# Constant rows filled earlier, first page loads and transposes inside the dense stage, a shared half chunk with gate and up in one product, and a final stage by half batches

**Trace summary.** How to read it: one execution, slowest core, us unless ns; L and a number is a source line. 1 busy time by engine, 2 the same in 40 slices (tenths; PEclk the granted TensorE clock), 3 DMA queues, 4 the chain that set the end, 5 groups by cost and what they waited for, 6 DMA issues and landing times.

```text
span 644.5 us, 11527 instructions
## 1 busy us (share of the span) xinstructions
PE 514.5 (80%) x3524; PEld 395.3 (61%) x3524; DVE 417.2 (65%) x998; ACT 342.8 (53%) x701; POOL 335.2 (52%) x350
## 2 busy tenths in 40 slices
PE   0638699999999998878987886869999999999300
PEld 0425455556565553466776674759998999999300
DVE  5647777798879767239736631536987666665267
ACT  1241276587669468755442312636886666666204
POOL 6353471464347124225376575503667877877515
PEclk9967699999999999979997995898999999999755
DMA  6051445165153440340046332617999888876593
GB/s 261 11 163 46 137 139 164 44 186 171 35 178 129 149 130 3 97 136 0 5 143 203 112 108 85 197 57 220 248 238 185 140 140 147 138 136 98 84 365 130
DMA packets 70843, 86.34 MB, mean 134 GB/s; under 512 B 6081, under 2 KB 64001, under 8 KB 70785
## 3 DMA queue, kind: packets, MB, share of 16 engines
q1 hardware_dynamic: 54224, 64.20, 31.8%
q0 software_dynamic: 14448, 19.31, 16.9%
q10 hardware_dynamic: 2112, 2.10, 0.9%
HBM read 33.68 MB, written 39.12 MB: 113 GB/s over the span
## 4 chain that ended last, share of the span: by engine, by line
PE 31%; DVE 9%; DMA 5%; issue 4%; another core or an unknown queue 3%; ACT 2%; POOL 1%; SPq 0%; POOLq 0%; ACTq 0%; DVEq 0%
PE gate_ps L1917 11%; PE y_ps L1940 6%; PE y_ps L1882 3%; PE gate_ps L939 3%; PE up_ps L939 3%; PE m_ps L1896 2%; DMA added<-acc_dram 2%; DMA acc_dram<-yout,xin 2%; DVE hid L1657 1%; PE up_ps L1928 1%; DVE total L1750 1%; PE up_ps L1929 1%; PE y_ps L939 1%; DVE ystats L1752 1%
## 5 line engine op out<-in xcount | busy, mean ns | idle before, releaser
L1275 POOL DMA_INDIRECT acc_dram<-yout,xin x79 | 123.4, 1562 | 67.8 <-ACT yout L1403 36.6
L704 DVE TENSOR_REDUCE nmax<-a_ps 128x2 f32<-128x768 f32 (+3 forms) x88 | 96.0, 1121 | 14.4 <-PE a_ps L838 14.0
L591 ACT ACTIVATE probs<-a_ps 128x1024 f32<-128x1024 f32 (+1 forms) x96 | 81.3, 883 | 33.0 <-PE a_ps L860 28.7
L492 POOL TENSOR_SCALAR_AFFINE_SELECT probs<-probs 128x256 f32<-128x256 f32 (+1 forms) x96 | 47.3, 503 | 95.7 <-ACT probs L591 95.7
L1263 POOL DMA_INDIRECT xs_dram<-xrow,idx x64 | 64.8, 1012 | 41.5 <-issue 18.3
L1917 PE MATMUL gate_ps<-w_all,rxT_hi 128*128 x316 | 78.6, 331 | 2.5 <-DVE rxT_lo L1729 1.4
L1723 DVE TENSOR_TENSOR h<-rsilu,gate_ps 128x176 f32<-128x176 f32 x79 | 26.6, 337 | 48.1 <-ACT rsilu L1382 41.3
L1940 PE MATMUL y_ps<-w_all,hT_hi 128*128 x237 | 57.2, 310 | 0.6 <-DVE hT_lo L1734 0.5
L1917 PEld LDWEIGHTS gate_ps<-w_all,rxT_hi 128*128 128x128 f32 x316 | 53.1, 192 | 4.1 <-issue 3.6
L833 PE MATMUL a_ps<-KTt,QT 96*128 96x128 bf16 (+3 forms) x256 | 50.8, 309 | 4.5 <-DVE nmax L704 2.2
L860 PE MATMUL a_ps<-QT,KTt 99*128 99x512 bf16 (+3 forms) x256 | 49.3, 308 | 5.2 <-DMA QT<-nT 2.2
(11 more groups left out here) (289 smaller groups left out, 1387.5 us busy)
## 6 DMA issues: line engine op xcount, KB each, us to landing
xin<-xs_dram SPq DMA_DIRECT2D x79, 136.5 KB
xs_dram<-zeros SPq DMA_DIRECT2D x7, 1365.0 KB, 6.8
w_all<-in_wex_dram SPq DMA_DIRECT2D x16, 480.0 KB
QT<-parts SPq DMA_DIRECT2D x48, 128.0 KB
KTt<-parts SPq DMA_DIRECT2D x48, 128.0 KB
acc_dram<-zeros SPq DMA_DIRECT2D x6, 640.0 KB, 8.0
x_all<-in_x_dram SPq DMA_DIRECT2D x4, 512.0 KB, 7.4
acc_dram<-yst SPq DMA_DIRECT2D x4, 512.0 KB
```

The costliest lines, as they stand in the source:

```text
L492: pool.affine_select(out=pr, in_=pr, pattern=[[0, nh], [1, P]], compare_op=ALU.is_ge, fill=0.0, base=0, channel_multiplier=-1).then_inc(ma ...
L591: nc.scalar.activation(dst, src, ACT.Exp, scale=float(DH) ** -0.5).then_inc(a_act, 1)
L704: nc.vector.tensor_reduce(nmax[:, i, h:h + nh].rearrange("p (b h) -> p b h", h=hb), src, AX.X, ALU.max, negate=True).then_inc(a_dve, 1)
L1275: pool.indirect_dma_start(out=acc[a][:, :], out_offset=bass.IndirectOffsetOnAxis(ap=xin[:, p % XIN, XROW - 1:XROW].bitcast(mybir.dt.uint32 ...
```

**Starting point.**

| | us |
|---|---|
| median of 3 runs | 643.99 (642.93 to 644.51) |
| profiled execution, its own time | 646.21 |
| its span | 644.5 |

**Computes.**

```python
x = x + _layernorm(attention(_layernorm(x), Wq, Wk, Wv, Wo))      # rope, causal softmax
xn = _layernorm(x)
topk_w, topk_idx = top_k(softmax(xn @ gate_w.T), 4)               # normalised, spread to "combine"
shared = (silu(xn @ Wg.T) * (xn @ Wu.T)) @ shared_down.T          # Wg, Wu: 704 x 256 each
shared = shared * sigmoid(xn @ shared_gate_vec.T)
for e in range(16):
    acc += (silu(xn @ w_g[e].T) * (xn @ w_u[e].T)) @ w_d[e].T * combine[:, e]
x = x + _layernorm(shared + acc)
```

**Change tried.**

- The ones of KTt are written as 32 bit words that hold two bf16 ones, so that half as many elements are written. GpSimd fills buffer 0 before it computes the first roots (scales(0)) instead of after; VectorE fills buffer 1 ahead of its first statistics, instead of GpSimd in the midst of the first attention pass.
- The first page loads no longer wait for the last batch's shared result: its store is issued behind the load of page 4. The first two pages are transposed by TensorE, and split by ScalarE and VectorE, ahead of the last dense down product. ScalarE no longer waits for the stores ahead of the page loop.
- The sixth chunk puts its 64 gate columns and its 64 up columns in one product. Its hidden rows are 64; their low part is put in rows 64 to 127 of the high tile, with the down weights twice, so that two matmuls do for three.
- The final stage works on 8 half batches instead of 4 batches.

```diff
@@ -22,10 +22,12 @@
 SH = -(-SI // P)
+FHALF = SI % P
 LCOLS = KT * 2 * I + D
...
 PAGES = (B * S * K - E) // P + E
+TWO_ONES = 1.0 + 0x3F80 / 2 ** 23
 ORDER_S = [0, B - 1, 1, 2]
@@ -260,6 +262,7 @@
         ones_set = sem("ones_set")
+        late_ones_set = sem("late_ones_set")
         w_hi = sem("w_hi")
@@ -437,12 +440,12 @@
             pool.tensor_copy(ident16[:], ident[:]).then_inc(pool_const, 1)
-            scales(0)
             pool.wait_ge(pool_const, 6)
...
             pool.wait_ge(ones_set, 1)
-            pool.memset(KTt[SR:P, 0, :, :], 1.0).then_inc(ones_set, 1)
+            pool.memset(KTt[SR:P, 0, :, :].rearrange("p h s -> p (h s)").bitcast(F32), TWO_ONES).then_inc(ones_set, 1)
             pool.wait_ge(ones_set, 2)
+            scales(0)
             pool.wait_ge(ids_in_sem, 16)
@@ -464,13 +467,6 @@
                                        ALU.subtract).then_inc(low_ready, 1)
-                elif kind == "vmove" and a == 0:
-                    before = [it[0] for it in seg.items[:seg.items.index(item)]]
-                    pool.wait_ge(roped, 4 + before.count("rot"))
-                    pool.wait_ge(low_ready, 4 + before.count("mid"))
-                    pool.memset(KTt[SR:P, 1, :, :], 1.0).then_inc(ones_set, 1)
-                    pool.wait_ge(ones_set, 3)
                 elif kind in ("stat", "add"):
@@ -634,6 +630,8 @@
+            nc.vector.memset(KTt[SR:P, 1, :, :].rearrange("p h s -> p (h s)").bitcast(F32), TWO_ONES
+                             ).then_inc(late_ones_set, 1)
             statistics(0)
@@ -822,7 +820,8 @@
                             pe.wait_ge(put_in[i], 16 * SLOTS * 2 * (a + 1))
-                        pe.wait_ge(ones_set, 2 if a == 0 else 3)
+                        pe.wait_ge(ones_set, 2)
+                        pe.wait_ge(late_ones_set, 1)
                         pe.wait_ge(w_lo, 3)
...
@@ -1136,13 +1135,14 @@
-        def load_sums(eng, b, which):
-            rows = slice(b * S, (b + 1) * S)
+        def load_sums(eng, h, which):
+            tiles = slice(h * TB // 2, (h + 1) * TB // 2)
+            rows = slice(tiles.start * P, tiles.stop * P)
             for a in which:
                 to = added[:, a - 1] if a else total
-                eng.dma_start(to[:, b * TB:(b + 1) * TB, :], acc[a][rows, :].rearrange("(n p) d -> p n d", p=P)
-                              ).then_inc(total_in[b], 16)
+                eng.dma_start(to[:, tiles, :], acc[a][rows, :].rearrange("(n p) d -> p n d", p=P)
+                              ).then_inc(total_in[h], 16)
@@ -1183,7 +1183,6 @@
                 expert(k)
-            store_shared(B - 1)
@@ -1193,6 +1192,8 @@
                 sp.dma_start(xin[:, q % XIN, :], xs[q * P:(q + 1) * P, :]).then_inc(xin_in[q % XIN], 16)
+                if q == 4:
+                    store_shared(B - 1)
                 k = early + (q - 5) // 2
@@ -1205,8 +1206,8 @@
             sp.wait_ge(r_y, PAGES)
-            for b in range(B):
-                load_sums(sp, b, range(0, ACCS, 2))
+            for h in range(2 * B):
+                load_sums(sp, h, range(0, ACCS, 2 if h % 2 else 3))
             for h in range(2 * B):
...
@@ -1278,8 +1279,9 @@
-            for b in range(B):
-                root(b, y_var, mv[:, b, :, 1], y_eps, y_root, rs[:, b])
+            for n in range(2 * B):
+                tiles = slice(n * TB // 2, (n + 1) * TB // 2)
+                root(n, y_var, mv[:, tiles, 1], y_eps, y_root, rs[:, tiles])
...
@@ -1331,14 +1333,25 @@
                 act.wait_ge(gate_ready, n + 1)
-                nc.scalar.activation(silu[:, n % 2, :], gate_ps[:, n % 2, :], ACT.Silu).then_inc(silu_done, 1)
+                rows = slice(0, FHALF if n % SH == SH - 1 else P)
+                nc.scalar.activation(silu[rows, n % 2, :], gate_ps[rows, n % 2, :], ACT.Silu).then_inc(silu_done, 1)
+            def rows_high(q):
+                if q < PAGES:
+                    act.wait_ge(r_turned, q + 1)
+                    if q >= 2:
+                        act.wait_ge(r_gu, q - 1)
+                    nc.scalar.copy(xT_hi[:, q % 2], m_ps[:, q % 2, 0:D].rearrange("p (k n) -> p k n", k=KT)
+                                   ).then_inc(r_xhi, 1)
...
                 act.wait_ge(hid_done, n + 1)
-                nc.scalar.copy(hid_hi[:, n % 2, :], hid[:, n % 2, :]).then_inc(hid_hi_done, 1)
+                rows = slice(0, FHALF if n % SH == SH - 1 else P)
+                nc.scalar.copy(hid_hi[rows, n % 2, :], hid[rows, n % 2, :]).then_inc(hid_hi_done, 1)
                 if n in NEXT_X:
@@ -1353,6 +1366,9 @@
                     exponentials(1)
+                if n == NSTEP - 1:
+                    rows_high(0)
+                    rows_high(1)
                 if n % SH == SH - 1:
@@ -1370,23 +1386,13 @@
-            act.wait_ge(down_done, NSTEP)
-            for i in range(2):
-                act.wait_ge(ysh_stored[i], 16 * (B // 2))
-            for p in range(-2, PAGES + 2):
+            for p in range(PAGES + 2):
                 if 0 <= p < PAGES:
...
                     nc.scalar.activation(rsilu[:, p % 2, :], gate_ps[:, p % 2, 0:I], ACT.Silu).then_inc(r_silu, 1)
-                q = p + 2
-                if q < PAGES:
-                    act.wait_ge(r_turned, q + 1)
-                    if q >= 2:
-                        act.wait_ge(r_gu, q - 1)
-                    nc.scalar.copy(xT_hi[:, q % 2], m_ps[:, q % 2, 0:D].rearrange("p (k n) -> p k n", k=KT)
-                                   ).then_inc(r_xhi, 1)
+                rows_high(p + 2)
                 q = p - 1
@@ -1410,16 +1416,14 @@
                 act.wait_ge(y_added[i], 16 * len(range(i, PAGES, ACCS)))
-            for b in range(B):
-                load_sums(act, b, range(1, ACCS, 2))
-            for b in range(B):
-                act.wait_ge(y_shift, b + 1)
-                for s in range(TB):
-                    i = b * TB + s
+            for h in range(2 * B):
+                load_sums(act, h, range(1, ACCS - h % 2))
+            for h in range(2 * B):
+                act.wait_ge(y_shift, h + 1)
+                for i in range(h * TB // 2, (h + 1) * TB // 2):
                     ins = nc.scalar.activation(total[:, i, :], total[:, i, :], ACT.Identity,
-                                               bias=shift[:, b, s:s + 1], scale=rs[:, b, s:s + 1])
-                    if s % 2:
-                        ins.then_inc(y_scaled, 1)
+                                               bias=shift[:, i:i + 1], scale=rs[:, i:i + 1])
+                ins.then_inc(y_scaled, 1)
@@ -1653,9 +1657,13 @@
                 dve.wait_ge(silu_done, n + 1)
-                dve.wait_ge(up_ready, n + 1)
-                nc.vector.tensor_tensor(hid[:, n % 2, :], silu[:, n % 2, :], up_ps[:, n % 2, :],
-                                        ALU.mult).then_inc(hid_done, 1)
+                if n % SH == SH - 1:
+                    nc.vector.tensor_tensor(hid[0:FHALF, n % 2, :], silu[0:FHALF, n % 2, :],
+                                            gate_ps[FHALF:P, n % 2, :], ALU.mult).then_inc(hid_done, 1)
+                else:
+                    dve.wait_ge(up_ready, n // SH * (SH - 1) + n % SH + 1)
+                    nc.vector.tensor_tensor(hid[:, n % 2, :], silu[:, n % 2, :], up_ps[:, n % 2, :],
+                                            ALU.mult).then_inc(hid_done, 1)
@@ -1681,7 +1689,10 @@
                 dve.wait_ge(hid_hi_done, n + 1)
-                nc.vector.tensor_tensor(hid_lo[:, n % 2, :], hid[:, n % 2, :], hid_hi[:, n % 2, :].bitcast(F32),
+                last = n % SH == SH - 1
+                rows = slice(0, FHALF if last else P)
+                to = hid_hi[FHALF:P, n % 2, :] if last else hid_lo[:, n % 2, :]
+                nc.vector.tensor_tensor(to, hid[rows, n % 2, :], hid_hi[rows, n % 2, :].bitcast(F32),
                                         ALU.subtract).then_inc(hid_lo_done, 1)
@@ -1699,6 +1710,13 @@
+            def rows_low(q):
+                if q < PAGES:
+                    dve.wait_ge(r_xhi, q + 1)
+                    nc.vector.tensor_tensor(xT_lo[:, q % 2], m_ps[:, q % 2, 0:D].rearrange("p (k n) -> p k n", k=KT),
+                                            xT_hi[:, q % 2].bitcast(F32), ALU.subtract).then_inc(r_xlo, 1)
@@ -1713,7 +1731,9 @@
-            for p in range(-2, PAGES + 1):
+            rows_low(0)
+            rows_low(1)
+            for p in range(PAGES + 1):
                 if 0 <= p < PAGES:
...
@@ -1742,40 +1758,43 @@
-            def gathered(b):
-                rows = slice(b * TB, (b + 1) * TB)
-                dve.wait_ge(total_in[b], 16 * ACCS)
+            def half_batch(h):
+                return slice(h * TB // 2, (h + 1) * TB // 2)
+            def gathered(h):
+                tiles = half_batch(h)
+                dve.wait_ge(total_in[h], 16 * ACCS)
                 for a in range(ACCS - 1):
-                    link(nc.vector.tensor_tensor(total[:, rows, :], total[:, rows, :], added[:, a, rows, :], ALU.add))
```

(88 more changed lines are left out.)

**Predicted.** Three stretches were to carry the sum: blocking fills at the start, TensorE in the dense stage and its idle transition, VectorE's wait in the last stage. 6 + 0.5 + 4.5 + 4.5 + 3 = 18.5 us off, so 625.5 us, range 618 to 632.

**Effect.** The edit saved 2.9% of the run time.

The changed kernel took 629.47 us (median of 4 executions, 625.45 to 631.75) against 644.25 us before (4 executions, 642.93 to 648.63) on the same chip. The ratio is 0.9705, 95% interval 0.9662 to 0.9748: 14.8 us less by the medians. The profiled pair is 20.8 us apart (spans 644.5 and 623.7 us).

A forecast was written before the change was run, and what follows sets the result against it.

The forecast's parts named there:

- five gains: Whole kernel: first fill 6 us, second fill 0.5, dense stage 4.5, transition 4.5, last stage 3; 18.5 us in all.
- the start: Before the first projection and in attention: 6 us off for the first KTt fill, 0.5 for the removed second.
- the first fill: GpSimd's KTt fill at the start: about 7 us of blocking before the first projection; 6 us expected off.
- the second: GpSimd's second KTt fill, removed: saves 0 to 1 us, called 0.5.
- The feared collision: Kernel start: VectorE's own new fill may delay GpSimd's a little, so 6 us off instead of about 7.
- The dense stage: Last chunk of each batch: 1.9 us saved four times, some hidden by VectorE's routing; 4.5 us taken.
- The transition: Dense end to first page's product: 7 us of TensorE idle goes, unloaded first late expert returns about 2.5; 4.5 us net.
- The last stage: Final sums: half batches let VectorE start about 2.5 us sooner and shorten the final chain by 0.5; 3 us.
- The strongest objection: Wider loads and earlier pages collide, late experts stall every page pair, dense issue gaps grow; about 648 us, slower chance 0.02.

The follow-up runs named there:

- a later comparison: The changed kernel run once more, on the chip of the follow-up experiments, against the kernel before: 628.32 us, ratio 0.9639 (0.9565 to 0.9712).

**Why the prediction was right.**

The forecast was 625.5 us, in a range of 618 to 632 us, and the kernel took 629.47 us against 644.25. It added up five gains to 18.5 us; the medians moved by 14.8 us, the profiled pair by 20.8, and a later comparison gave 628.32 us against 651.58. The sum was right in direction and range, in part by luck: the start was worth 11.0 us in the traces where 6.5 was forecast, and of the 12 us forecast for the rest the profiled pair shows 9.8.

**Main cause: the fills of ones.** These are the two fills of the key tile's rows 96 to 127: one on GpSimd at the start, one on GpSimd in the midst of the first attention pass, which is now on VectorE at the start. With both put back, and all else changed, the kernel took 639.13 us instead of 628.32, and the dense stage started 11.3 us later (288.4 us instead of 277.1, where the kernel before has 288.5). That is the largest single part of the gain, and all of what the attention stage gained. The rest of the change is the smaller part: with both fills back the kernel was still 1.6% faster than the one before (ratio 0.984, 0.9786 to 0.9893).

**The start: right in mechanism, too small in size.** The forecast took 6 us for the first fill and 0.5 us for the second. The first alone, put back, moved the dense stage by 7.9 us and the time by 6.9 us. Its 6.95 us on GpSimd lay on VectorE's second normalised tile, which took 7.09 us in the kernel before, and everything in attention follows from those tiles. The forecast left out that GpSimd's fill of V, 0.94 us just ahead, moved with it: it lay on the first tile in the same way, which took 1.28 us where it takes 0.41 in the changed kernel. The two tiles together took 8.29 us, and 0.73 us without the fills. Whether the earlier place would do without the halved width, or the other way round, was not tried. The feared collision of VectorE's new fill with GpSimd's did not come: they overlap from 3.47 to 5.28 us and take 3.47 and 3.51 us, and GpSimd's takes 3.51 us without the other too. The Trainium skill ("SBUF — State Buffer", Who interferes with whom) says that VectorE's tensor_scalar can take the port pair that it shares with GpSimd, that whoever is second then waits for the other's whole instruction, and that a tensor_reduce never does. The traces agree on the waiting: each tensor_scalar ended 0.15 us after a fill, while nine row maxima (tensor_reduce) took 9.20 us beside the second fill in the kernel before and 9.20 us without it in the changed one. On who comes second they leave a doubt, as the first tile's row starts 0.19 us ahead of the fill of V that it outlasts.

**What was missed: in the traces the two fills do not add.** In its trace the second fill alone cost 0.2 us at the dense start, as forecast, but on top of the first it cost 3.4 us (288.4 against 285.0). With it the nine puts of rotated blocks hold SyncE's queue for 12.17 us instead of 10.27, and the row maxima behind them go out 0.8 us later.

What costs more is where TensorE runs at the lower of its two levels (1.2 GHz instead of 2.4). With both fills moved, or only one of them, six products of 512 columns just ahead of the row maxima start 0.43 us apart, and behind an idle wait of 0.9 to 2.0 us the starts are 0.23 us apart. Time lost ahead of a wait is at least in part absorbed by it. With both fills put back the products behind the wait start 0.43 us apart, after 3.28 us of idle time, and in the kernel before too, after 2.21 us. The scores of one query group come 4.25 us behind the ones before instead of 2.26, which is 2 of the 3.2 us that the single effects leave unexplained. Over the stretch from 10 to 95 us the mean granted clock is 0.80 in the two traces with both fills late and 0.84 in the six others. Why the level falls behind the wait in those two is not shown; neither the idle wait nor the pace ahead of it was varied by itself.

The times alone do not show the surplus: 6.9 us for the first fill, about 5 us for the second (633.2 against 628.32, intervals overlapping), 10.8 us for both. The one trace with the second fill alone is of the fastest of its four executions, 626.1 us against 633.2 to 638.4 for the others, so that its 0.2 us may not hold for them.

**The dense stage: 1.3 of the 4.5 us can be placed.** The forecast counted 1.9 us four times and took off a good part for steps bound by VectorE. In the first pair of traces the stage gained 2.9 us, and 1.0 of them lies ahead of the first product of the shared expert. From there to the last results six profiles with the half chunk took 139.8 to 143.8 us, mean 141.3, and the two with the full chunk 142.1 and 144.7. In the last step, the only one that can be read cleanly, the half chunk saved 1.30 us (5.30 to 4.00) and not 1.9. The down product is 0.5 us shorter. Of the 1.37 us for the up product only 0.8 are saved, as the silu ran beside it and now stands on the path by itself, and silu, product and split take as long for 64 rows. With the full chunk put back the time was 629.02 us, against 628.32 in an earlier comparison, with intervals that overlap. The term that missed is the count of near-equal savings; what the first three batches save, or whether VectorE's routing and the scatter hide it, is not shown.

**The transition: about the right two numbers.** The forecast said that 7 us of idle TensorE go and 2.5 us come back, as the first late expert is loaded only after the dense end. The first page's product starts at the dense end instead of 7.0 us later. ScalarE then waits 3.58 us for that expert, and by page 6 the pages are 4.0 us ahead. Converting the experts four pages later took away 2.3 to 2.8 us of delay at page 6; 1.56 us of TensorE's stop remained, for a page load behind the expert's in the queue. From the dense end to the last page result the gain is 5.5 us in the first pair (173.2 against 167.7), forecast 4.5, and the six traces with the changed transition and the conversions in their place lie between 166.7 and 168.9. This part was not put back by itself.

**The last stage: half.** Forecast 3 us, measured 1.8 us in the pair (35.4 against 33.6 us from the loads to the end) and 1.1 to 1.9 us over seven profiles with half batches. The earlier start came as forecast (5.0 us after the loads instead of 7.9). The miss is the work: from VectorE's first sum to the end of its last it now takes 26.2 us instead of 25.1, as 16 sums of 0.71 us replace 8 of 1.24. It was not put back by itself either.

**The strongest objection** was that late experts would stall every page pair. It did not happen in the changed kernel, but it is real: with the conversions four pages later the kernel took 656.3 us, 1.1% more than the one before (ratio 1.0108, 1.0017 to 1.0198), as the experts' loads then waited for conversions (50.6 us in all, against 3.8 in the changed kernel) and held the page loads behind them.

**Left open.** Single executions of the same code differ by up to 4 us between dense start and dense end (139.8 to 143.8 us). In the stretch where GpSimd scatters rows, TensorE's matmuls start 0.7 us apart in one place (377.7 to 379.1 us with the full chunk) and ScalarE waits for something that the profile does not name, 25.5 us in all in the kernel before. This spread hides the small terms, and no run here isolates its cause.

**What to carry to other kernels.**

Before moving a constant fill, look for what the other engine does beside it: a fill that looks harmless on GpSimd cost VectorE its full length (7.09 us for a tile of 0.41), and a second one of 0.94 us that nobody had counted moved with it. Writing two bf16 ones as one 32 bit word halved the fill (6.95 to 3.51 us). Two delays may cost more together than singly, where the second shifts TensorE's slower stretch to behind a wait, so test them together as well as singly, and profile more than one execution of each. When a wait is taken away ahead of a loop, follow the in-order queues behind it: here a load that waits for a conversion stands in front of the page loads, and a shift of four pages that freed 2.3 to 2.8 us at page 6 cost 28 us in all.

**What the hardware showed that was not expected.**

- GpSimd and VectorE wrote ones at the same time, 4096 words for each of 32 partitions, in 3.51 and 3.47 us. GpSimd's time halved with the elements at the same bytes (8192 bf16: 6.95 us). The Trainium skill ("VectorE: DVE Perf Modes", Zero memsets can be issued as uint32) gives one cycle for each element whatever the type, for VectorE's memset. GpSimd's rows go the same way; VectorE made no fill of 16 bit elements here, so for it no run shows this.
- Fills by GpSimd stopped one kind of VectorE operation for their full length (tensor_scalar, 7.09 us instead of 0.41) and left another alone (nine row maxima, 9.20 us with and without).
- The same second fill, which sent the row maxima out 0.8 us later, cost 0.2 us at the dense start in one trace and 3.4 us in another; in the second, products behind the idle wait ran at half the pace. That this is the cause of the difference is a reading of two traces.
